# ScalarE copies both halves of an image's transforms before it waits for GpSimd's sum

### Which function is being tuned?

```python
f = jnp.fft.fftshift(jnp.fft.fft2(images))      # images: 64 x 3 x 518 x 518, f32
f = f * mask.astype(f.dtype)
f = f[:, :, cy - 96:cy + 96, cx - 96:cx + 96]
power = jnp.abs(f).astype(jnp.float32)
power_sorted = power.reshape(B, C, CROP * CROP)[:, :, idx]
```

### What does the change do?

In each step of ScalarE's loop, `copy_high` of image n comes ahead of the wait for GpSimd's sum (`added`), and `copy_second` of image n-1 comes ahead of that wait and of the root of image n-2. The square of image n-1 stays last.

```diff
             def steps(base, peeled, entry=None, at=None):
                 for j in range(XB):
+                    copy_high(base + j, j, peeled and j < 2)
+                    if not (peeled and j == 0):
+                        copy_second(base + j - 1, j - 1, peeled and j - 1 < 2)
                     if not (peeled and j < 2):
                         act.wait_ge(added, base + j - 1)
-                    copy_high(base + j, j, peeled and j < 2)
-                    if not (peeled and j < 2):
-
                         if entry is not None and j == 2 and entry >= 2:
                             act.wait_ge(stage_out[entry % 2], 16 * FLUSH * (entry // 2))
                         root(base + j - 2, j - 2, *at(j - 2))
                     if not (peeled and j == 0):
-                        copy_second(base + j - 1, j - 1, peeled and j - 1 < 2)
                         square(base + j - 1, j - 1, peeled and j - 1 < 2)
```

### What did one profiled run look like?

One profiled execution on the slowest core, in us unless ns is written; L12 is line 12 of the kernel. 1 busy time (PEld: TensorE's weight loads), 2 busy tenths in 40 slices (PEclk: granted clock), 3 DMA queues, 4 the chain that ended last, 5 costly groups with the idle time before them and its releaser, 6 DMA issues. The chain is left out here.

```text
span 1579.1 us, 47621 instructions
## 1 busy us (share of the span) xinstructions
PE 1368.7 (87%) x19203; PEld 1285.5 (81%) x19203; DVE 889.8 (56%) x1514; ACT 480.9 (30%) x1134; POOL 344.3 (22%) x384
## 2 busy tenths in 40 slices
PE   7999999999999999999999999308999899849990
PEld 6888898898898898889889889308999888739990
DVE  1677777777777777777777777200111285521115
ACT  1333333333333333333333333103334322203330
POOL 0111111111111111111111111027777400040004
PEclk9999999999999999999999999758999987559995
DMA  7666666788865799955789864687555300057972
GB/s 279 239 233 231 231 234 235 252 266 268 268 213 210 240 264 262 264 210 214 240 267 266 267 218 161 107 159 221 158 157 158 93 1 1 1 172 212 270 224 69
DMA packets 195173, 317.13 MB, mean 201 GB/s; under 512 B 136968, under 2 KB 153148, under 8 KB 170556
## 3 DMA queue, kind: packets, MB, share of 16 engines
q1 hardware_dynamic: 183740, 283.35, 57.2%
q0 software_dynamic: 11392, 33.24, 7.3%
HBM read 277.22 MB, written 39.32 MB: 200 GB/s over the span
## 5 line engine op out<-in xcount | busy, mean ns | idle before, releaser
L313 PE MATMUL rows<-ktab,fold_y 128*64 128x98 f32 x12288 | 566.8, 250 | 0.5
L313 PEld LDWEIGHTS rows<-ktab,fold_y 128*64 128x64 f32 x12288 | 530.1, 137 | 21.9 <-DVE fold_y L372 6.4
L495 POOL TENSOR_TENSOR power<-token_rows 98x196 f32<-98x196 f32 x192 | 164.4, 856 | 838.6 <-ACT token_rows L447 838.6
L383 DVE TENSOR_TENSOR fold_x<-rows,high 128x392 f32<-128x392 f32 x384 | 199.3, 561 | 238.2 <-issue 141.9
L349 PE MATMUL cols<-ktab,fold_x 128*98 128x98 f32 x3072 | 318.5, 257 | 0.0
L349 PEld LDWEIGHTS cols<-ktab,fold_x 128*98 128x98 f32 x3072 | 286.3, 169 | 30.0 <-issue 12.3
L368 DVE TENSOR_TENSOR fold_y<-image 128x1024 f32<-128x1024 f32 x192 | 233.3, 1215 | 22.2 <-DMA image<-in_x 22.2
L372 DVE TENSOR_TENSOR fold_y<-image 128x1024 f32<-128x1024 f32 x192 | 233.0, 1213 | 0.0
L447 ACT ACTIVATE token_rows<-token_rows 98x392 f32<-98x392 f32 x192 | 101.8, 530 | 379.4 <-DVE token_rows L394 379.4
L651 PE MATMUL bank<-weight,by_sign 128*128 128x192 f32 x864 | 161.9, 346 | 20.1 <-ACT by_sign L849 20.1
L651 PEld LDWEIGHTS bank<-weight,by_sign 128*128 128x128 f32 x864 | 156.9, 264 | 20.6 <-issue 18.3
(11 more groups left out here) (148 smaller groups left out, 787.1 us busy)
## 6 DMA issues: line engine op xcount, KB each, us to landing
image<-in_x SPq DMA_DIRECT2D x192, 1024.0 KB, 4.9
power<-mags SPq DMA_DIRECT2D x28, 514.5 KB
power<-mags SPq DMA_DIRECT2D x56, 257.2 KB
w_fc<-in_w_fc SPq DMA_DIRECT2D x24, 576.0 KB, 4.4
w_proj<-in_w_proj SPq DMA_DIRECT2D x24, 576.0 KB, 5.6
weight<-in_tok_w SPq DMA_DIRECT2D x12, 432.0 KB, 5.3
low<-left_cols SPq DMA_DIRECT2D x192, 4.6 KB
low<-left_rows SPq DMA_DIRECT2D x192, 4.6 KB
```

What stands on the lines that cost most here:

```text
L313: mm = nc.tensor.matmul(parity(rows_ps[i][h][m:m + MH, j * U:(j + 1) * U], g), fold_y[:, i, 2 * g + a, q * P + m:q * P + m + MH], ktab[:, ...
L383: ins = nc.vector.tensor_tensor(fold_x[:, i, 2 * k:2 * k + 2].rearrange("p a u -> p (a u)"), a, b, op)
L495: ins = nc.gpsimd.tensor_tensor(power2[:, i].rearrange("p (w v) -> p w v", w=2), squares[:, i, :, 0:V], squares[:, i, ::-1, V:U], ALU.add)
```

### How fast was the old version?

| | before |
|---|---|
| median of 3 runs | 1583.46 us (1580.25 to 1602.66) |
| the profiled execution | 1580.93 us, span 1579.1 us |
| TensorE busy | 1368.7 us (87%) |
| VectorE busy | 889.8 us (56%) |
| ScalarE busy | 480.9 us (30%) |
| GpSimd busy | 344.3 us (22%) |
| moved by DMA | 317.13 MB, mean 201 GB/s |

### Faster or slower?

The edit saved 4.1% of the run time.

| | before | after |
|---|---|---|
| median | 1584.72 us (4 runs, 1580.25 to 1602.66) | 1523.27 us (4 runs, 1515.17 to 1531.89) |
| ratio | | 0.9594, 95% interval 0.9537 to 0.965 |
| span of the profiled execution | 1579.1 us | 1516.3 us |
| row transforms, first to last start | 43.7 to 996.9 us | 44.6 to 934.4 us |
| from there to the end of the span | 582.2 us | 581.9 us |

The kernel became faster by 4.1%. In the profiled executions all of it lies in the transform stage, from here on "the stage", which is shorter by 953.2 - 889.8 = 63.4 us; the part behind it takes as long as before.

A forecast was written before the change was run, and what follows sets the result against it. A ring through four engines was taken to set the pace, 4.96 us per image; removing 49.7 us of leftover waits, plus a few, less a little for transfers, gave 1583.5 - 50 = 1533 us, 8 in 10 between 1522 and 1553.

The forecast's parts named there:

- a ring that the change opened: Transform stage: fold_x, combine, square, GpSimd's add, copy of high, next fold_x set the pace through four engines, 4.96 us per image.
- The way to no gain: ScalarE's second copy waits for column matmuls, delaying square, root and next copy of high; 4.96 us stays, about 1582 us (within 2%: 0.11).
- The sum: Transform-stage gain: 49.7 us, plus a few for small waits, less a little for transfers; 1583.5 - 50 = 1533 us.
- 49.7 us that TensorE's leftover matmuls waited: Wait once per four images for VectorE's combine, 49.7 us over the transform stage, taken as the slack against the ring.
- a few for small waits of row matmuls: TensorE's transform stage: small waits of row matmuls also go, adding a few us to the gain.
- a little where transfers crowd: Transform stage: a little of the gain is lost where image transfers crowd.
- 4.96 less about 0.26 is 4.7 us per image: Transform stage after the change: TensorE becomes the bound at 4.7 us per image, where the pace was 4.96 us.
- the granted clock of 0.98: TensorE in the transform stage: busy 94.7 of 100 us at this clock, so little idle time.
- The deduction for transfers: The 264 GB/s stretch would need some 280 GB/s and DMA share 0.92; images arriving late could cost 10 to 20 us.

### Why was the prediction right in its mechanism and too small in its sum?

**What bounded the kernel before: right.** The main cause of the 63 us by which the transform stage became shorter (953.2 to 889.8 us) is a ring that the change opened. The prediction named it and counted four engines; it runs through three, VectorE, ScalarE and GpSimd, and TensorE waits on it. VectorE's fold_x for one image could start only after ScalarE's copy of high, the copy stood in program order behind GpSimd's add, the add needed ScalarE's square, the square needed VectorE's combine, and the combine follows fold_x in VectorE's program order, with half an image fold between them. One turn took 4.99 us per image (the 46 rounds from 69.32 to 987.37 us took 19.96 us each, for four images), and TensorE's own work took 4.63 us (18.51 us for four images after). After the change TensorE was busy in 100.00 of 100 us and set the pace. Moving only the copy of high gave all of it (1519.04 us, ratio 0.9602); moving only the second copy gave nothing (1581.71 us, ratio 0.9977). With the old order and an add shorter by 0.17 us, the time fell to 1549.4 us, where 192 x 0.17 us puts it.

**The way to no gain: rightly thought unlikely.** The prediction feared that the second copy, now ahead of the root, would hold ScalarE until it came late to the next copy of high. It does wait long for TensorE's columns (2.31 us in the timeline), but the copy of high then starts without any wait, before the row transform has ended.

**The sum: mis-sized, 50 us where the stage gave 63.4.** The failed step is the sum of the 49.7 us that TensorE's leftover matmuls waited, "plus a few for small waits of row matmuls, less a little where transfers crowd", and with it "4.96 less about 0.26 is 4.7 us per image": it put the falls of TensorE's clock at nothing. The difference was 4.99 - 4.63 = 0.36. The 49.7 us are 39 waits, and the loop runs 47 times; in seven of the eight rounds without a wait TensorE had just run 3.4 us at half clock, and the 1.6 us lost there filled the place of the wait. The slack was there but was spent on slow matmuls, which count as busy. Such a round took 468.62 - 448.52 = 20.10 us from leftovers to leftovers, one with a wait 428.54 - 408.56 = 19.98. So the falls cost nearly nothing before, and a sum over waits misses the slack that they used up. In numbers, stage against stage: 49.7 us of leftover waits and 1.3 us for the first leftovers' data, less 3.1 us that after waits for the same data, is 47.9; six falls fewer, 6 x 1.60 = 9.6; and 5.9 us are left for the small losses, 0.15 us in each of the 39 rounds with a wait. Part of these are waits of the row matmuls' weight loads for the image fold, 36 times, 6.4 us in the wait list; how much of them reached the matmuls is not shown.

The period that the sum needed could be read from the trace of before. At full clock and without a wait, TensorE's column matmuls started 413.83 - 409.41 = 4.42 us apart and the leftovers took 409.41 - 408.56 = 0.85 us, so four images are 4 x 4.42 + 0.85 = 18.5 us of TensorE's own work, where the round took 19.96. The 46 rounds behind the second leftovers took 918.1 us before and 851.5 us after, 66.6 us less. After reached its second leftovers 3.2 us later than before (28.9 against 25.6 us behind the start of the stage, for the longer wait for data and the fall behind it), and 66.6 less 3.2 is the 63.4 us.

**The clock: read, but not used.** The prediction quoted the granted clock of 0.98 and gave it no term. It rose to 1.00, because TensorE no longer idled. That the idle time brings the falls is shown by the full change with 1.43 us of idle time put back per four images: 15 falls instead of one, and 1607.8 us. There each fall cost its full 1.6 us (rounds of 21.61 against 20.01 us), since no ring was left in whose slack it could hide. The Trainium skill ("TensorE: Matmul & The Clock Gate", section "A second HAM failure mode: psum-queue depth-cycling"; HAM is its name for the unit that sets this clock) tells of a kernel in which TensorE "micro-idles between MM groups frequently enough that HAM oscillates"; the traces here agree, with idle times of 1.3 us every 20 us. What decides behind which of these idle times the clock falls, 7 of 39 before and 15 of 48 with the idle time put back, no run shows.

**The deduction for transfers: it wasn't needed.** The prediction gave 10 to 20 us to images that might arrive late at 280 GB/s. The busiest stretch ran at 282 GB/s with a DMA share of 0.94, and VectorE waited for no image inside the stage. This allowance set the upper bound (1533 + 20 = 1553 us), and in the estimate itself "a little" for transfers cancelled the "few" for small waits. Below the estimate the prediction kept only 11 us: the lower bound of 1522 us lies just above what the ratio makes of before (0.9594 x 1584.7 = 1520 us).

What stays open: why single runs of one kernel differ by about 1% (1515 to 1532 us after). Their mean granted clock differs too (0.912 to 0.927), but only one execution of each kernel has a trace.

### What carries over to other kernels?

Where every engine waits a little and none is full, look for a ring: follow one turn through the timeline and compare its length with the busiest engine's own work for the same item. The gain of opening it is about the difference of these two periods times the number of items, with the busiest engine's work read where it neither waits nor runs at a lower clock. The sum of the waits that the profile lists can be too small, because a slower clock can hide slack as busy time. In an in-order queue, put the operations that others wait for ahead of a wait for a slow helper, and leave the wait to the one operation that needs it; here one copy moved was the whole gain.

### What did the runs show of the hardware that was not expected?

- Idle times of TensorE of 1.3 to 1.4 us once in some 20 us went with falls of its granted clock to half for 3.4 us: seven in the stage of the kernel before, 15 with 1.43 us of idle time put in by hand. With GpSimd's add halved in the kernel before, the idle times were 0.67 us in the mean (30.2 us in 45 waits) once in 19.3 us, and the clock stayed at 1.00 in each 100 us from 100 to 900 us.
- A fall cost 1.6 us where TensorE set the pace (rounds of 21.61 against 20.01 us) and 0.12 us where the ring of the other engines did (20.10 against 19.98 us).
- GpSimd's add of 98x98 elements took 0.689 us and of 98x196 took 0.856 us: half the elements saved a fifth of the time. An estimate from these two alone, if the time grows evenly with the row: 1.7 ns for each element of a row and some 0.52 us that don't depend on size.
